# A semaphore of its own for the identity, and later waits for the other constant tables

## The edit

The float32 identity gets a semaphore of its own, `ident_in`; it is loaded first, as before, and TensorE's opening wait is for it alone. TensorE waits for the other tables ahead of its first row maxima (step `mx`), ScalarE in the step `zT`, where it first uses gamma and beta. GpSimd waits for them in the step `xn` of batch 0, behind the powers -0.5, and makes `minus_far` there instead of at its start. No instruction of arithmetic is added or dropped, and the DMAs and their order stay.

```diff
--- before.py
+++ after.py
@@ -207,7 +207,7 @@
 SHARED_EVENTS = ["full", "free0", "free1", "free2", "free3",
                  "pv_free", "acc_free", "probs_used0", "probs_used1", "probs_used2", "probs_used3", "biased",
                  *(f"weights{n}" for n in range(PLACES_OF_WEIGHTS)), "masked", "minus_far", "bias_near", "dve",
-                 "pool", "const_in", "w0_in", "w1_in", "rope_in", "rel0_in", "rel1_in", "moe0_in", "layer1_in", "built", "cleared",
+                 "pool", "ident_in", "const_in", "w0_in", "w1_in", "rope_in", "rel0_in", "rel1_in", "moe0_in", "layer1_in", "built", "cleared",
                  "bias_max", "bias_exp", "ones"]
 
 
@@ -331,7 +331,7 @@
         earlier = rowc[:, 40:40 + GROUPS * GROUPS].rearrange("p (a b) -> p a b", a=GROUPS)
 
 
-        CONST = [(ident, eye), (col, cols), (rowc, rows), (identb, eye_b), (causal, causal_t)]
+        CONST = [(col, cols), (rowc, rows), (identb, eye_b), (causal, causal_t)]
         MOE0 = [(gate0, m0_gate), (only, one_expert), (b2row, m0_b2), (up0, m0_up), (down0, m0_down)]
         LAYER1_WEIGHTS = [(W2, w2), (router, m1_router), (shared, m1_shared), (gw1, m1_gate_w), (uw1, m1_up_w),
                           (dw1, m1_down_w)]
@@ -415,6 +415,7 @@
                 heads = slice(half * H // 2, (half + 1) * H // 2)
                 sp.dma_start(biasT[:, heads], rel_t[:, heads]).then_inc(sem[f"rel{half}_in"], 16)
 
+            load([(ident, eye)], "ident_in")
             load(CONST, "const_in")
             load([(W0, w0)], "w0_in")
             load_bias(0)
@@ -520,7 +521,7 @@
 
         @block.tensor
         def _(pe):
-            pe.wait_ge(sem["const_in"], 16 * len(CONST))
+            pe.wait_ge(sem["ident_in"], 16)
             pe.wait_ge(sem["built"], 2)
             pe.wait_ge(sem["cleared"], 1)
 
@@ -678,6 +679,7 @@
                     u = item[2]
                     if item[2:] == max_items(u)[0][1:]:
                         if u == 0:
+                            pe.wait_ge(sem["const_in"], 16 * len(CONST))
                             pe.wait_ge(sem["bias_max"], 2)
                         elif u == 3:
                             pe.wait_ge(sem["bias_max"], 4)
@@ -822,7 +824,6 @@
             act.wait_ge(sem["built"], 2)
 
             act.activation(spare[:, 2 * SPARES:2 * SPARES + 1], const[:, 0, 0:1], ACT.Exp)
-            act.wait_ge(sem["const_in"], 16 * len(CONST))
 
             def full(key):
                 act.wait_ge(sem["full"], FULL[key] + 1)
@@ -866,6 +867,7 @@
                     act.wait_ge(e["rstd"], 1)
                     by_token(m.zb, m.xn, m.S[2], e["zb"])
                 elif kind == "zT":
+                    act.wait_ge(sem["const_in"], 16 * len(CONST))
                     r, free = place_of(item)
                     act.wait_ge(e["zaT"], 1)
                     act.activation(m.zaT, PS[:, r, :], ACT.Identity, scale=gamma, bias=beta).then_inc(free, 1)
@@ -1310,9 +1312,6 @@
                     last = pool.memset(t[:].rearrange("p t h c -> p (t h) c")[:, :, DH:DH + 1], 1.0)
             last.then_inc(sem["built"], 1)
             pool.wait_ge(sem["built"], 2)
-            pool.wait_ge(sem["const_in"], 16 * len(CONST))
-            unfused(nc.gpsimd, "pool")
-            pool.tensor_scalar(minus_far[:], col[:, 11:11 + H], -1.0, None, ALU.mult).then_inc(sem["minus_far"], 1)
 
             def step(instruction):
 
@@ -1360,6 +1359,11 @@
                     pool.wait_ge(e["variance"], 1)
                     power(S[4], S[4], -0.5).then_inc(e["rstd_za"], 1)
                     power(S[2], S[1], -0.5).then_inc(e["rstd"], 1)
+                    if b == 0:
+                        pool.wait_ge(sem["const_in"], 16 * len(CONST))
+                        unfused(nc.gpsimd, "pool")
+                        pool.tensor_scalar(minus_far[:], col[:, 11:11 + H], -1.0, None, ALU.mult)\
+                            .then_inc(sem["minus_far"], 1)
                 elif kind == "v0" and b == 1:
                     for n, (lo, rest) in enumerate(((2, m.rq), (0, m.rk))):
                         p3 = staging(0, b, n)
```

## The program it belongs to

```python
xn = _layernorm(x)
# layer 0: causal attention with a relative bias, on a second layernorm of xn
def _L0_attn_ref(x, Wq, Wk, Wv, Wo, rel, ln_gamma, ln_beta):
    xn = _layernorm(x, ln_gamma, ln_beta)
    scores = einsum(q / sqrt(8), k) + rel[:, clip(i - j, 0, 128)]      # causal, softmax
    return x + (softmax(scores) @ v) @ Wo.T
# layer 0, second branch: rmsnorm, latent attention with rope, then 4 experts, the best one taken
def _L0_ffn_ref(x, norm1_w, norm2_w, ...):
    x = x + mla_attention(rmsnorm(x, norm1_w), ...)
    return x + moe(rmsnorm(x, norm2_w), ...)
x = x + _L0_attn_ref(xn, ...) + _L0_ffn_ref(xn, ...)
xn = _layernorm(x)
# layer 1: attention with a learned metric, and 32 experts in 8 groups, 8 of them weighted
x = x + _L1_attn_ref(xn, ...) + _L1_ffn_ref(xn, ...)
```

## The kernel as it stood

| | us |
|---|---|
| median of 3 runs | 492.45 (492.09 to 494.06) |
| the profiled execution, its time | 493.49 |
| its slowest core's span (core 4) | 491.3 |
| spans of all cores | 484.2 to 491.3 |
| mean granted TensorE clock of the cores | 0.928 to 0.944 |

### Profiler output for the unedited kernel

One profiled execution on the slowest core, in us unless ns is written; L12 is line 12 of the kernel. 1 busy time (PEld: TensorE's weight loads), 2 busy tenths in 40 slices (PEclk: granted clock), 3 DMA queues, 4 the chain that ended last, 5 costly groups with the idle time before them and its releaser, 6 DMA issues.

```text
span 491.3 us, 8466 instructions; the slowest of 8 cores (484.2 to 491.3 us)
## 1 busy us (share of the span) xinstructions
PE 431.2 (88%) x3074; PEld 187.1 (38%) x3082; DVE 331.4 (67%) x595; ACT 264.4 (54%) x386; POOL 137.2 (28%) x222
## 2 busy tenths in 40 slices
PE   3698867578989899999999969999999999989992
PEld 3454533323444544544444444334343323222121
DVE  2798698978787875663656367678768676766132
ACT  2753234267877675544255335422122787879972
POOL 4356550002243340200220322573333313030011
PEclk9976658879999999999999987999999999999998
DMA  7765638830503000000000351767052100000000
GB/s 201 257 190 148 179 90 242 299 67 3 110 24 66 3 4 0 2 3 0 0 1 0 129 129 38 197 212 159 21 178 87 51 17 1 2 1 1 3 21 21
DMA packets 30512, 38.81 MB, mean 79 GB/s; under 512 B 3516, under 2 KB 24896, under 8 KB 29568
## 3 DMA queue, kind: packets, MB, share of 16 engines
q1 hardware_dynamic: 29416, 37.76, 27.4%
q10 hardware_dynamic: 1056, 0.52, 0.4%
HBM read 27.98 MB, written 10.09 MB: 77 GB/s over the span
## 4 chain that ended last, share of the span: by engine, by line
PE 43%; issue 6%; ACT 5%; DVE 5%; POOL 4%; DMA 3%; SPq 0%; POOLq 0%; DVEq 0%; ACTq 0%
PE PS L621 7%; PE PS L815 5%; PE PS L740 4%; PE PS L595 4%; PE PS L752 4%; PE PS L804 4%; PE PS L805 3%; PE PS L568 3%; ACT probs L935 3%; DVE nmax L1120 2%; PE PS L552 2%; PE PS L707 1%; PE PS L547 1%; PE PS L773 1%; DMA kst<-scratch_parts 1%
## 5 line engine op out<-in xcount | busy, mean ns | idle before, releaser
L1120 DVE TENSOR_REDUCE nmax<-PS 128x2 f32<-128x1024 f32 (+3 forms) x152 | 171.8, 1162 | 32.1 <-PE PS L582 16.0
L935 ACT ACTIVATE probs<-PS 128x1024 f32<-128x1024 f32 (+1 forms) x160 | 143.0, 940 | 56.0 <-DVE PS L1137 38.1
L568 PE MATMUL PS<-kst,qst 48*128 48x512 bf16 (+3 forms) x384 | 64.5, 356 | 17.3 <-ACT probs L935 7.7
L595 PE MATMUL PS<-qst,kst 50*128 50x512 bf16 (+3 forms) x384 | 55.9, 342 | 7.7 <-ACT probs L935 3.5
L621 PE MATMUL PS<-probs,vb 128*9 128x512 f32 (+3 forms) x512 | 55.1, 514 | 2.5 <-ACT probs L935 1.5
L1430 POOL TENSOR_SCALAR_AFFINE_SELECT probs<-probs 128x256 f32<-128x256 f32 x64 | 25.2, 407 | 83.4 <-ACT probs L935 82.8
L1324 POOL TENSOR_TENSOR st<-st,const 128x4 f32<-128x4 f32 x34 | 23.6, 706 | 75.6 <-ACT zb L948 49.1
L1137 DVE TENSOR_TENSOR PS<-PS,biasT 128x512 f32<-128x512 f32 x64 | 36.6, 623 | 12.0 <-PE PS L595 11.9
L568 PEld LDWEIGHTS PS<-kst,qst 48*128 48x128 bf16 x384 | 19.8, 97 | 57.7 <-issue 16.7
L595 PEld LDWEIGHTS PS<-qst,kst 50*128 50x128 bf16 x384 | 15.3, 95 | 59.6 <-issue 20.5
L1447 POOL TENSOR_TENSOR t<-t,biasT 128x512 f32<-128x512 f32 x22 | 27.8, 1269 | 35.5 <-DVE t L1298 25.7
(11 more groups left out here) (255 smaller groups left out, 598.9 us busy)
## 6 DMA issues: line engine op xcount, KB each, us to landing
biasT<-scratch_weights SPq DMA_DIRECT2D x64, 128.0 KB, 3.2
qst<-scratch_parts SPq DMA_DIRECT2D x24, 192.0 KB, 3.5
kst<-scratch_parts SPq DMA_DIRECT2D x24, 192.0 KB, 4.8
biasT<-in_rel_t SPq DMA_DIRECT2D x2, 1024.0 KB, 10.0
scratch_parts<-q SPq DMA_DIRECT2D x5, 384.0 KB, 3.4
scratch_parts<-k SPq DMA_DIRECT2D x5, 384.0 KB, 2.6
scratch_parts<-q SPq DMA_DIRECT2D x5, 256.0 KB, 3.0
scratch_parts<-k SPq DMA_DIRECT2D x5, 256.0 KB, 2.3
```

Source lines behind the costliest of these rows:

```text
L568: mm = nc.tensor.matmul(PS[:, place + i, c - keys:c], stack_of(m.qst, i)[:, s, hl // 2, qt * 128:(qt + 1) * 128], stack_of(m.kst, i)[:, s, ...
L595: mm = nc.tensor.matmul(PS[:, ring + i, c:c + T - q0], stack_of(m.kst, i, ROWS + MAX_PARTS)[:, u % 2, hl // 2, kt * 128:(kt + 1) * 128], s ...
L935: act.activation(probs[:, n % 4, :, 0:w], PS[:, r:r + 2, 0:w], ACT.Exp, scale=1.0 if a == 0 else RSQ8).then_inc(free, 2)
L1120: dve.tensor_reduce(m.nmax[:, s, qt].rearrange("p (n i) -> p i n", i=2) [:, :, heads[0] // 2:heads[-1] // 2 + 1], PS[:, place:place + 2, 0 ...
```

## Timing with the edit

The edit saved 0.59% of the run time.

The changed kernel takes 490.34 us (median) against 492.66 us for the kernel before, run beside it. The ratio is 0.9941, with a 95% interval of 0.9926 to 0.9956: 0.6% faster. Two later comparisons gave 0.9927 (0.9902 to 0.9951) and 0.9944 (0.9922 to 0.9966). The profiled execution took 488.93 us; its cores span 480.0 to 486.9 us at granted clocks of 0.935 to 0.946. The medians take in one execution each of over 540 us, in a slower state of the chip; the ratios leave such executions out.

What follows compares the result with a forecast made beforehand. The prediction took a chain through all engines to bound the first 15 us; 492.45 - 2.4 = 490.05 us, with a little taken off the gain for unmoved DMA waits, gave 490.2 us, range 487.6 to 492.9 us.

Steps and rivals of the forecast that it cites:

- GpSimd's wait held the chain: Kernel start: GpSimd's first power waits for the last constant table; the change moves it from 8.34 to 5.75 us, 2.6 us earlier.
- TensorE's earlier release gives nothing beyond that: Before the first transposes: TensorE needs the normalised tokens anyway, warming matmuls only run sooner; no gain beyond GpSimd's 2.6 us.
- VectorE's addition to the bias table caps the shift at 2.4 us: VectorE's minus_far addition still ends at 14.58 us, so rq moves from 16.99 to 14.58 us at best.
- the rival that the prediction named: TensorE idle before first transposes, then half clock: up to 4.2 us lost, about 494.3 us; slower by over 0.5%: chance 0.10.
- Nearly all of the shift reaches the end: Behind rq, one fixed order with TensorE and VectorE nearly full: nearly all of 2.4 us reaches the end.

## Review

### Why the prediction was right in the time, and wrong in one of its steps

The forecast of 490.2 us met 490.34 us, and the range of 487.6 to 492.9 us held it. The main cause of the gain that the runs show is the pair of waits for all the constant tables, at the start of GpSimd and of TensorE, taken together. With both gone the kernel is 0.56 to 0.73% faster (ratios 0.9941, 0.9927 and 0.9944). With TensorE's wait put back it is 0.16% faster (0.9984, side by side with the 0.9944; other comparisons gave 0.9980 and, once, 0.9937), and with GpSimd's put back 0.12% (0.9988), in a set where the kernel before read 0.9975 against itself. The pair is not all of it: with both put back, and only the separate semaphore and ScalarE's later wait left, the ratio was 0.9977, so about 0.2% is shared by a version whose start is not earlier. The 0.9937 is not explained: in its profile, too, the first projection had come only 0.3 us earlier than in the kernel before, and the full change on the same chip read 0.9927.

**GpSimd's wait held the chain: right.** The forecast was that GpSimd's first power -0.5 would start 2.6 us earlier, when VectorE's statistics are ready. On the mean core it came 2.24 us earlier (7.97 to 5.73 us); the 2.6 us were those of the slowest core, where the tables landed late.

**TensorE's earlier release gives nothing beyond that, since the warming matmuls only run sooner: wrong.** This is the step that failed. The prediction looked for a gain on top and did not ask what happens to GpSimd's gain without it. In the kernel before, the warming ran from 7.5 to 11.9 us on the mean core, and ScalarE wrote the tokens for TensorE's transposes from 10.4 to 12.8 us. The two ended nearly together, so neither wait could be seen to cost much beside the other. With the tokens 2.3 us earlier and TensorE's wait kept, the tokens are ready by 10.5 to 10.8 us and the transposes still start at 11.8 to 12.5 us, behind the warming, and the first projection at 13.5 to 14.4 us (13.8 us in the kernel before). With the same late wait but two warming matmuls instead of ten, the transposes started at 8.99 us and the kernel took 0.9921 of the time before. So the warming matmuls, which TensorE works off ahead of the transposes, are what stood in the way, and either an earlier release or a shorter warming makes GpSimd's gain count. ScalarE's later wait was not tested alone.

**VectorE's addition to the bias table caps the shift at 2.4 us: right as a mechanism, too large as a size.** The addition still started at 12.1 us in the mean, with the landing of its table. But the VectorE instruction behind it that takes ScalarE's first projection output moved by 16.43 - 14.75 = 1.68 us, not by 2.4 us. On two cores it started as the addition ended, so they met the cap. On three others the clock took the difference, which is the rival that the prediction named: a fall of the clock behind the idle time that the change makes.

**The clock could fall in the new idle time: it did, at a smaller price.** On three of eight cores (five and two of eight in two later executions) TensorE's clock fell to half shortly before the first projections; in the kernel before, on none. Windows of the changed kernel, core 0 and core 6, and what the first projection took on each:

```profile
8.00:14.00 6.00, 6.00 (x18) 3.59 (x19) 2.17 (x1) 3.23 (x9) 0.93 (x3) 0.72 0.99 298
...
11.50 1.91 PE L648 MATMUL PS<-zaT,W 128*128 128x512 f32 x2
```

```profile
8.00:14.00 6.00, 5.01 (x21) 2.65 (x21) 2.46 (x3) 4.43 (x12) 1.40 (x3) 1.00 0.95 282
...
11.34 1.02 PE L648 MATMUL PS<-zaT,W 128*128 128x512 f32 x2
```

Core 0 had 0.72 of the clock between 8 and 14 us and its projection took 1.91 us; core 6 had 1.00 and 1.02 us. From VectorE's first normalising to the end of its statistics of the second batch the three cores needed 10.3 to 10.7 us, the two undisturbed ones 9.1 us, as most cores of the kernel before. On one more core the clock reads 1.00, but its passes ran at the slow pace until 12.4 us (six took 1.45 us, against 0.83 us at full clock), and it needed 9.8 us. The rival had 4.2 us as its price, for a stretch of 31 to 36 us; the fall came earlier and cost 1.2 to 1.6 us on three cores, which is 0.5 us in the mean of eight, most of what the shift lost on its way from 2.3 to 1.7 us. The Trainium skill, page "TensorE: Matmul & The Clock Gate", section "Part 1: The HAM clock gate (the "warmup" mystery)", calls the default state throttled and the window in which activity is watched free-running, so that one kernel meets it differently from run to run; the difference between cores 0 and 6 agrees with that. The fall is seen most where the idle time is longest: with TensorE released early and GpSimd's wait put back, TensorE was idle for 3.32 us on one core before the transposes, and seven of eight cores read a clock of 0.50 by 12 us.

**Nearly all of the shift reaches the end: right in the sum, not shown term by term.** At VectorE's statistics of the second batch, at some 17 us, the shift was 1.7 us (1.4 and 1.5 us in later executions), and at 268 us 2.2 us (2.0 and 2.3 us); the time fell by 0.6 to 0.7%, 2.8 to 3.6 us. The cores' mean spans of the profiled executions were 488.0 and 487.7 us before and 483.9, 487.2 and 484.8 us after. So part of the match of 2.4 us predicted with about 2.9 us measured is luck: behind VectorE's addition the shift was 1.7 us and not 2.4 us, and something later made it good. Where, shows when every version is set beside the kernel before. The lead at 268 us is that of the same VectorE instruction against the kernel before, in one profiled execution of each, mean of eight cores. The idle time is TensorE's ahead of the matmuls of `kst` and `qst` at some 283 us, where it waits for a transfer; in the profile of the kernel before it is 2.0 us. The spans are means over eight cores and all executions that the ratios use, with standard errors of 0.2 to 0.5 us. All are in us.

| version | lead at 268 us | idle at some 283 us | mean span | kernel before beside it |
|---|---|---|---|---|
| the kernel before, again | 0.5 | 1.9 | 488.7 | 488.9 |
| the full change, three sets | 2.2, 2.0, 2.3 | 1.7, 2.0, 2.0 | 484.8, 486.1, 485.6 | not on record, 488.9, 488.0 |
| TensorE's wait put back, three sets | -0.1, -1.3, -0.6 | 0.9, 0.9, 0.9 | 486.7, 486.8, 486.7 | 488.9, 488.4, 488.0 |
| GpSimd's wait put back | -1.2 | 1.5 | 488.9 | 488.9 |
| both waits put back | -1.1 | 1.4 | 486.8 | 488.4 |
| TensorE's wait put back, two warming matmuls | 1.4 | 0.6 | 484.3 | 488.0 |

The kernel before on core 0, the full change on core 0 and the version with TensorE's wait put back on core 4 (of its third set):

```profile
283.47 0.39 PE L568 MATMUL PS<-kst,qst 48*128 48x512 bf16 x2 [1.76 <-DMA kst<-scratch_parts]
```

```profile
284.00 0.39 PE L569 MATMUL PS<-kst,qst 48*128 48x512 bf16 x2 [2.08 <-DMA kst<-scratch_parts]
```

```profile
283.68 0.39 PE L570 MATMUL PS<-kst,qst 48*128 48x512 bf16 x2 [0.48 <-DMA kst<-scratch_parts]
```

Up to 268 us only the versions in which the warming no longer stands between early tokens and the transposes lead by more than 0.5 us. At 283 us the versions that undo a part of the change wait 0.5 to 1.4 us less for a transfer than the kernel before, the full change at most 0.3 us less, and by that they get back some of what their start lacks. So the spans of the full change are 2.5 to 2.8 us shorter than the kernel before's, but those with both waits put back are 1.6 us shorter as well. The pair of waits, compared with both put back, is thus worth 0.3 to 0.5% of the ratios, and about 1 us of the spans (on different chips); why the transfer at 283 us is waited for less in some versions, and what part the clock has behind it, stays open.

### What to carry to other kernels

Before a wait is called free, ask what its engine does behind it: work put in to fill idle time (here 4.4 us of warming matmuls) becomes the critical path as soon as the other engine is faster. Two waits that end together must be taken away together, and experiments that undo one at a time, and then both, show it; here either half alone was worth at most 0.2% in all comparisons but one, both 0.6 to 0.7%, and the version with both undone still 0.2%. A small gain is also worth following to the end of the program: part of this one was made or lost at a wait 270 us behind the change. The Trainium skill's rule in "DMA: Bandwidth & Descriptors", section "Rules for kernel authors", is to issue a DMA early and wait on its semaphore late; the change does the second half of it. It paid here because one table of five was needed at the start (3.3 us) and the others over 4 us later (`minus_far` was made of one at 9.2 us).

### What the runs showed of the hardware that was not expected

- The start of the warming runs at half speed though the windows read a clock of 1.00 there: 20 passes of 128 columns took 4.30 us on core 0 of the changed kernel, while 6 such passes at full clock took 0.83 us, which makes 2.8 us for 20. The records of the granted clock only begin at 6 to 16 us in the profiles of this case; before them a 1.00 means no record.
- Half-clock stretches come again in the same places of the program (about 22 to 29, 41 to 56, 62 to 76, 93 to 104, 288 to 298 us), with lengths that differ by core. At equal code the cores of one execution span up to 7 us apart, and the shorter span goes with the higher mean clock (480.0 us at 0.946, 486.9 us at 0.935).
- On one of the chips, in a second execution of the kernel before, the granted clock had a third level in one dense stretch of expert matmuls, 0.82 of full clock on core 2 (TensorE busy 15.00 of 15.00 us):

```profile
306.00:321.00 15.00, 15.00 (x38) 5.79 (x37) 10.38 (x17) 4.62 (x8) 7.99 (x9) 0.82 0.71 205
```

It shows in the changed kernel there too, so it explains no difference between the two.
